# Two experts' short last tiles share one tile in a routed FFN with a convolution attention

## The chip, the cores and the metric

The kernel runs on 1 core of a Trainium2 chip. The metric is the device time of one execution, in microseconds (us). Three timed executions of the kernel before gave 527.24, 525.31 and 526.32 us; their median is 526.32 us.

## The reference, cut to what matters

The input x is 4 x 1024 tokens of 256 elements. After a layer norm, two branches are added to x:

```python
xn = layernorm(x)
x = x + attn(xn, W_A, W_V, W_O, b_O) + ffn(xn, router_w, w1, w2)

# attn: 16 heads; z = softmax over positions of xn @ W_A.T; each head is a causal
# convolution of its 16 columns of values by z, then W_O and b_O
roll = zp[:, :, (i - j) % S] * (j <= i)
out = einsum('bhij,bjhd->bihd', roll, v)

# ffn: 8 experts, top 2 of each token, all tokens computed in the reference
probs = softmax(xn @ router_w.T);  topk_vals, topk_idx = top_k(probs, 2)
for eid in range(8):
    w = sum(where(idx == eid, vals, 0))
    out += w[:, None] * (gelu(x_flat @ w1[eid].T) @ w2[eid].T)
```

Each expert has 256 x 1024 weights W1 and 1024 x 256 weights W2. The kernel computes only the top 2 experts of each token: 8192 token rows in all. The routing of the reference's inputs, counted from the reference itself, gives the experts 0 to 7 these rows: 948, 1102, 1015, 1132, 1005, 1013, 1000, 977.

## The kernel before, in words

**Preparation.** Rows of x are loaded and normalised, written to a table in HBM (`xn_table`: 256 elements and the 8 gate values of a token), and turned; logits, values and softmax numerators follow. VectorE then routes: top 2 by two rounds of maximum and scan, rows per expert (a product with ones on TensorE, `counts`), and, in steps that each wait for the one before (`step`), the place of every routed row. Experts are ordered by their number of rows, most first. Each holds ceil(rows / 256) tiles of TS = 256 rows, one expert behind the other: `e[0]` is its number of tiles, `e[2]` its first tile, `e[3]` its first place. A place is split into a column (128 places each, `colA`) and a row (`colR`). For four blocks of 16 columns of tokens, `one_hots` compares the column with an iota (`oha`), the row with an iota (`ohr`), and multiplies `oha` by the token number (`ohv`); TensorE's `list_block` multiplies `ohr` by `ohv` into the list of token numbers by place, of NCOL = 78 columns. VectorE turns it into `idt` (`list_done`), with pad rows where no token stands, and then makes the tables by tile: the expert of each tile (`tei`), the one-hot for its gates (`teoh`) and the number of tiles used, up to NTILE = 39. Until the list is there, TensorE computes values (`values`, `minus_hi`) with the list blocks in between.

**GpSimd's order.** Normalising half of the rows, then (after `gates_done`) eight DMAs that write the gates into `xn_table` (L450), then waits for these and for the list, then `gather(0)`, `gather(1)`, `next_rows(2)`, and the tiles. Both its gathers (L401) and its scatters (L426, which add y to out in HBM) are indirect DMAs that it issues itself.

**The tiles.** For each tile n: TensorE multiplies W1 (48 products of 128 x 128 weights with 256 columns: 8 chunks c of H, 2 of D, and 3 for the high and low halves in bf16), ScalarE computes gelu twice (L589, L590), VectorE the low half (L1070), TensorE multiplies W2 (3 x 8 products for each half m of 128 rows, into 256 columns), VectorE scales by the gate (L1092, y), GpSimd scatters y. In the tiles 1 to 26 TensorE also does the attention's convolutions, in 4 to 30 the output projections (L759, L768), whose rows GpSimd adds (L445). In tile n GpSimd first gathers the rows of tile n+3 (`next_rows`: it waits until tile n+2's rows have been used, because one buffer `xs` holds them, L411 to L412), then scatters. The rows of tile n+2 are split (L526, L1033) and turned by DMA transposes that SyncE issues (L342) in tile n. Tiles 0 to 31 always run; 32 to 38 stand in nested branches on the number of tiles used. A scatter of tile n waits for all of tile n-1; VectorE's y of tile n waits until the scatters of tile n-1 have landed.

The product that the change splits:

```python
o = ps_h[q][:, (c % 2) * TS:(c % 2 + 1) * TS]
for k in range(KD):
    for wl, xl in ((0, 0), (0, 1), (1, 0)):
        ins = nc.tensor.matmul(o, w1s[:, e, wl, k, c * P:(c + 1) * P], xT[:, n % 2, xl, k, :], ...)
```

## Time and profile before

| | |
|---|---|
| median of three executions | 526.32 us |
| the profiled execution | 526.96 us |
| its span in the profile | 525.1 us |
| PE (TensorE) busy | 506.6 us, 96% |
| DVE (VectorE) busy | 269.5 us, 51% |
| ACT (ScalarE) busy | 259.9 us, 49% |
| POOL (GpSimd) busy | 238.7 us, 45% |
| W1 products (L789) | 1632, that is 34 tiles of 48 |
| gathers (L401) / scatters (L426) | 74 / 68 |

Times in the views are us from the start of the span. The profiled execution's own time is 1.86 us longer than its span. A row of the timeline has start, duration, engine, line, operation, what is written and read with the shape, how many instructions were merged, and in brackets how long the engine was idle before and who ended that. Matmuls overlap in the pipeline, so their cost is the distance from start to start.

### The profile page before, as it was taken

The numbers are of one execution on the slowest core, as the hardware profiler recorded it, in microseconds if no ns is written. First come the engines' busy times: TensorE is split into PE (matmuls) and PEld (weight loads), VectorE is DVE, ScalarE is ACT, GpSimd is POOL, SyncE is SP. The second block draws the span as 40 slices with busy tenths as digits, with TensorE's granted clock in tenths as the row PEclk, the third lists the DMA queues.
The fourth block names the chain that finished last, engine by engine and source line by source line (L and its number), as shares of the span: only waits on it lengthen the run. The fifth ranks groups of instructions, "written<-read, shape, count | busy, mean of one in ns | idle before, by whom it ended". The sixth has DMA issues, their size and how long they took to land.

```text
span 525.1 us, 13882 instructions
## 1 busy us (share of the span) xinstructions
PE 506.6 (96%) x4982; PEld 449.4 (86%) x4982; DVE 269.5 (51%) x559; ACT 259.9 (49%) x486; POOL 238.7 (45%) x191
## 2 busy tenths in 40 slices
PE   8899989999999999999999999999999999999992
PEld 7678779999899999999999999999999998888881
DVE  6679955455444444544444445444454544444440
ACT  4957755444344444444444444444444444444540
POOL 3504224444436353635363535454454546555533
PEclk9999999999999999999999999999999999999997
DMA  9994887999979888998898989898999756555543
GB/s 284 433 315 108 270 287 165 265 245 253 216 155 217 162 229 139 190 216 204 157 195 202 199 160 204 193 210 161 182 198 189 134 117 124 89 85 82 87 68 64
DMA packets 93058, 97.86 MB, mean 186 GB/s; under 512 B 41456, under 2 KB 72048, under 8 KB 92912
## 3 DMA queue, kind: packets, MB, share of 16 engines
q1 hardware_dynamic: 74912, 69.48, 52.5%
q0 software_dynamic: 18080, 27.45, 32.4%
q8 instruction: 48, 0.79, 0.6%
q14 instruction: 18, 0.15, 0.2%
HBM read 70.26 MB, written 22.45 MB: 177 GB/s over the span
## 4 chain that ended last, share of the span: by engine, by line
PE 88%; DVE 6%; issue 1%; DMA 1%; ACT 1%; POOL 1%; DVEq 0%; ACTq 0%; POOLq 0%
PE bank L789 34%; PE bank L816 11%; PE bank L818 11%; PE bank L817 11%; PE bank L705 6%; PE bank L768 6%; PE bank L708 3%; PE bank L717 2%; PE bank L759 2%; DMA x_sorted<-xn_table,list 1%; PE bank L622 1%; DVE onehot_r L988 1%; PE bank L632 0%; POOL x_sorted L401 0%; DVE onehot_v L991 0%
## 5 line engine op out<-in xcount | busy, mean ns | idle before, releaser
L789 PE MATMUL bank<-xT_split,w1s 128*128 128x256 bf16 x1632 | 184.4, 273 | 0.2 <-issue 0.2
L589 ACT ACTIVATE gelu<-bank 128x512 f32<-128x512 f32 x136 | 81.2, 597 | 205.7 <-PE bank L789 205.5
L789 PEld LDWEIGHTS bank<-xT_split,w1s 128*128 x1632 | 159.3, 98 | 18.7 <-issue 0.3
L1070 DVE TENSOR_TENSOR gelu_lo<-gelu,gelu_hi 128x512 bf16<-128x512 f32 x136 | 94.2, 692 | 122.2 <-ACT gelu_hi L590 122.2
L401 POOL DMA_INDIRECT x_sorted<-xn_table,list x74 | 88.4, 1195 | 145.8 <-DVE gate L1045 118.9
L816 PE MATMUL bank<-w2s,gelu_hi 128*128 x544 | 148.3, 273 | 0.0
L818 PE MATMUL bank<-w2s,gelu_lo 128*128 x544 | 148.3, 273 | 0.0
L817 PE MATMUL bank<-w2s,gelu_hi 128*128 x544 | 148.3, 273 | 0.0
L426 POOL DMA_INDIRECT out<-y,list x68 | 111.8, 1644 | 54.1 <-DMA out<-attn_rows 27.3
L590 ACT ACTIVATE gelu_hi<-bank 128x512 bf16<-128x512 f32 x136 | 80.6, 592 | 0.0
L1092 DVE TENSOR_SCALAR y<-bank,gate 128x256 f32<-128x256 f32 x68 | 32.6, 481 | 70.6 <-PE bank L818 61.2
L817 PEld LDWEIGHTS bank<-w2s,gelu_hi 128*128 128x128 bf16 x544 | 53.2, 98 | 9.0
L816 PEld LDWEIGHTS bank<-w2s,gelu_hi 128*128 128x128 bf16 x544 | 53.3, 98 | 7.3 <-issue 0.8
L818 PEld LDWEIGHTS bank<-w2s,gelu_lo 128*128 128x128 bf16 x544 | 53.2, 98 | 6.1
L445 POOL DMA_DIRECT2D out<-attn_rows x16 | 21.1, 1320 | 51.0 <-DMA out<-y,list 48.2
L705 PE MATMUL bank<-v_split,toeplitz 128*128 128x256 bf16 (+7 forms) x384 | 41.3, 225 | 0.0
L708 PE MATMUL bank<-v_split,toeplitz 128*128 128x128 bf16 (+7 forms) x384 | 39.2, 195 | 0.0
L768 PE MATMUL bank<-w_o,attn_outT 128*128 128x256 f32 x128 | 34.1, 394 | 0.0
L705 PEld LDWEIGHTS bank<-v_split,toeplitz 128*128 128x128 bf16 x384 | 32.9, 98 | 1.4 <-issue 0.6
L708 PEld LDWEIGHTS bank<-v_split,toeplitz 128*128 128x128 bf16 x384 | 32.3, 97 | 0.3
L654 PE MATMUL bank<-w_v,xnT 128*128 128x256 f32 x128 | 30.5, 382 | 0.0
L654 PEld LDWEIGHTS bank<-w_v,xnT 128*128 128x128 f32 x128 | 23.9, 190 | 3.8
(130 smaller groups left out, 464.7 us busy)
## 6 DMA issues: line engine op xcount, KB each, us to landing
toeplitz<-z_reversed SPq DMA_DIRECT2D x32, 1024.0 KB
w_stage<-w1T SPq DMA_DIRECT2D x16, 512.0 KB, 5.0
w_stage<-w2T SPq DMA_DIRECT2D x16, 512.0 KB, 5.9
x_normed<-x SPq DMA_DIRECT2D x8, 512.0 KB, 7.0
xn_table<-x_normed SPq DMA_DIRECT2D x8, 512.0 KB, 13.0
out<-attn_rows POOLq DMA_DIRECT2D x16, 256.0 KB
x_sorted<-xn_table,list POOLq DMA_INDIRECT x74, 6.3
xT_split<-x_halves SPq DMA_TRANSPOSE x68
```

The costliest lines, as they stand in the source:

```text
L401: nc.gpsimd.indirect_dma_start(out=rows_of(n)[:, m, :], out_offset=None, in_=xn_dram[:, :], in_offset=bass.IndirectOffsetOnAxis(ap=idt[:, ...
L426: nc.gpsimd.indirect_dma_start(out=out[:, :], out_offset=bass.IndirectOffsetOnAxis(ap=idt[:, 2 * n + m:2 * n + m + 1], axis=0), in_=y[:, m ...
L589: nc.scalar.activation(act[:, q % 2, :], ps_h[q][:, :], ACT.Gelu)
L590: nc.scalar.activation(gh[:, 2 * q:2 * q + 2, :].rearrange("p c n -> p (c n)"), ps_h[q][:, :], ACT.Gelu).then_inc(gelu_done, 1)
L705: nc.tensor.matmul(ps_c[:, :, k:NJ, c], tz[:, j % 2, h, 0, t], v[:, :, HG * j + h, 0:NJ - k, :].rearrange("p l j d -> p l (j d)"), start=( ...
L708: ins = nc.tensor.matmul(ps_c[:, 0, k:NJ, c], tz[:, j % 2, h, 1, t], v[:, 0, HG * j + h, 0:NJ - k, :], start=False, stop=(k == NJ - 1), sk ...
L768: ins = nc.tensor.matmul(ps_o[o], aoT[:, o, c, :], wo[:, c, :], start=(c == 0), stop=(c == KD - 1))
L789: ins = nc.tensor.matmul(o, w1s[:, e, wl, k, c * P:(c + 1) * P], xT[:, n % 2, xl, k, :], start=(k == 0 and wl + xl == 0), stop=(k == KD - ...
L816: nc.tensor.matmul(ps_y[m], hi, w2s[:, e, c, D:2 * D], start=(c == 0), stop=False)
L817: nc.tensor.matmul(ps_y[m], hi, w2s[:, e, c, 0:D], start=False, stop=False)
L818: ins = nc.tensor.matmul(ps_y[m], lo, w2s[:, e, c, 0:D], start=False, stop=(c == KH - 1))
L1070: nc.vector.tensor_tensor(gl[:, 2 * q:2 * q + 2, :].rearrange("p c n -> p (c n)"), act[:, q % 2, :], gh[:, 2 * q:2 * q + 2, :].rearrange(" ...
```

## The change: what it does

NTILE goes from 39 to 38, NCOL from 78 to 76. VectorE marks, for each expert, whether its last tile holds at most 128 rows (at least 128 of its 256 places are pads); of those experts it takes the one with the largest and the one with the smallest end (`ends`). If there are two such experts, their last tiles go to tile 31 (`MIX`): the one half of 128 places belongs to one, the other to the other, and the other tiles move up. The number of tiles used is then the sum over the experts less one. If there are none or only one, tile 31 stays empty and the number is the sum plus one. GpSimd works out the labels of tiles and of columns (`labels`, 12 steps ahead of the eight writes of gates); VectorE's column one-hots read these labels in place of the iota and now stand behind the row one-hots. In tile 31 TensorE loads a second expert number and multiplies W1 in 96 products of 128 columns; GpSimd's second scatter waits for the first, since a token may be in both halves. Rows of tiles from 33 on are gathered into two buffers of their own in the toeplitz matrices' place.

```diff
-NTILE = (2 * TOK) // TS + NE - 1
+NTILE = (2 * TOK) // TS + NE - 2
+MIX = MAYBE - 1
+FAR = 99.0
+        xs2 = sb("x_sorted2", [P, 2, 2, ROW], F32, [cursor[0]])
         def rows_of(n):
+            if n > MAYBE:
+                return xs2[:, n % 2]
             return xs1 if n == 1 else xs
...
             def next_rows(n):
...
-                else:
+                elif n <= MAYBE:
                     pool.wait_ge(gate_done, n)
                     pool.wait_ge(xlo_done, n)
+                elif n <= MAYBE + 2:
+                    pool.wait_ge(conv_done, NU)
+                else:
+                    pool.wait_ge(gate_done, n - 1)
+                    pool.wait_ge(xlo_done, n - 1)
                 gather(n)
             def tile(n, convs, projs):
...
+                    if m == 1 and n == MIX:
+                        pool.wait_ge(acc_out, 16 * (acc_before(n) + 1))
...
+            def labels():
+                pool.wait_ge(starts_done, 1)
+                step(nc.gpsimd.tensor_tensor(ends[:, 2:3], ends[:, 0:1], ends[:, 1:2], ALU.add))
+                step(nc.gpsimd.tensor_scalar(ends[:, 2:3], ends[:, 2:3], 0.5, FAR, ALU.is_lt, ALU.mult))
+                step(nc.gpsimd.tensor_tensor(ends[:, 3:4], ends[:, 0:1], ends[:, 2:3], ALU.add))
+                step(nc.gpsimd.tensor_tensor(ends[:, 2:3], ends[:, 2:3], ends[:, 1:2], ALU.subtract))
+                rest = cf[:, C_S:C_S + NTILE + 1]
+                for i in range(2):
+                    step(nc.gpsimd.tensor_scalar(lab[:, 1, :], rest, ends[:, 2 + i:3 + i], None, ALU.is_ge))
+                    step(nc.gpsimd.tensor_tensor(lab[:, 0, :], lab[:, 1, :], rest, ALU.add))
+                    rest = lab[:, 0, :]
+                step(nc.gpsimd.tensor_copy(lab[:, 0, MIX:NTILE + 1:NTILE - MIX], ends[:, 2:4]))
+                for m in range(2):
+                    step(nc.gpsimd.tensor_scalar(colL[:, :, m], lab[:, 0, 0:NTILE], 2.0, float(m - 2), ALU.mult, ALU.add))
+                nc.gpsimd.tensor_scalar(colL[:, MIX, 1:2], ends[:, 3:4], 2.0, -2.0, ALU.mult, ALU.add
+                                        ).then_inc(labels_done, 1)
+            labels()
             pool.wait_ge(gates_done, 1)
...
(TensorE, tile)
+                half = [e, pe.value_load(tei[0:1, NTILE:NTILE + 1], min_val=0, max_val=NE - 1)] if n == MIX else [e, e]
...
+                        for m in range(2 if n == MIX else 1):
+                            rows = slice(m * P, (m + 1) * P) if n == MIX else slice(0, TS)
+                            for k in range(KD):
+                                for wl, xl in ((0, 0), (0, 1), (1, 0)):
+                                    ins = nc.tensor.matmul(o[:, rows], w1s[:, half[m], wl, k, c * P:(c + 1) * P],
+                                                           xT[:, n % 2, xl, k, rows],
...
(VectorE, behind e[2])
+            step(nc.vector.tensor_tensor(e[6], e[2], e[0], ALU.add))
+            step(nc.vector.scalar_tensor_tensor(e[7], e[0], float(TS), ps_cnt[:, 0:NE], ALU.mult, ALU.subtract))
+            step(nc.vector.scalar_tensor_tensor(last[:, 0], e[7], float(P), e[6], ALU.is_ge, ALU.mult))
+            step(nc.vector.tensor_scalar(last[:, 1], e[7], float(P), -FAR, ALU.is_lt, ALU.mult))
+            step(nc.vector.tensor_tensor(last[:, 1], last[:, 1], e[6], ALU.subtract))
+            nc.vector.tensor_reduce(ends[:, 0:2], last[:, :, :], AX.X, ALU.max).then_inc(starts_done, 1)
...
(VectorE, one_hots)
-                nc.vector.tensor_tensor(pairs(oha[:, u % 2]), iota(C_IA, NCOL), per_row(colA[:, k], NCOL),
+                nc.vector.tensor_tensor(pairs(ohr[:, u % 2]), labelled(ch[:, C_IR:C_IR + P], P), per_row(colR[:, k], P),
+                                        ALU.is_equal).then_inc(rows_done, 1)
+                if u == 0:
+                    v.wait_ge(labels_done, 1)
+                nc.vector.tensor_tensor(pairs(oha[:, u % 2]), labelled(flat(colL), NCOL), per_row(colA[:, k], NCOL),
                                         ALU.is_equal).then_inc(cols_done, 1)
-                nc.vector.tensor_tensor(pairs(ohr[:, u % 2]), iota(C_IR, P), per_row(colR[:, k], P),
-                                        ALU.is_equal).then_inc(rows_done, 1)
                 v.wait_ge(cols_done, u + 1)
...
(VectorE, tables by tile, behind the list: e[6] no longer here)
+            step(nc.vector.tensor_reduce(c[0][:, 0:1], e[0], AX.X, ALU.add))
+            step(nc.vector.tensor_scalar(c[0][:, 1:2], ends[:, 3:4], FAR, -2.0, ALU.is_lt, ALU.mult))
+            step(nc.vector.scalar_tensor_tensor(tef[:, NTILE + 1:NTILE + 2], c[0][:, 1:2], 1.0, c[0][:, 0:1],
+                                                ALU.add, ALU.add))
```

The W2 products and the gates of tile 31 take their expert by half in the same way.

## Rows read from the trace of the kernel before

**Rows 1.** The page's costliest groups: W1's matmuls and their weight loads.

```profile
L789 PE MATMUL bank<-xT_split,w1s 128*128 128x256 bf16 x1632 | 184.4, 273 | 0.2 <-issue 0.2
L789 PEld LDWEIGHTS bank<-xT_split,w1s 128*128 x1632 | 159.3, 98 | 18.7 <-issue 0.3
```

**Rows 2.** Busy by stretch: bounds, length, PE, PEld, DVE, ACT, POOL, clock, DMA, GB/s.

```profile
96.00:482.90 386.90, 386.31 (x3875) 347.61 (x3873) 187.78 (x347) 184.90 (x347) 186.97 (x133) 1.00 0.90 179
```

**Rows 3.** The chain that ended last, tiles 32 and 33: start, duration, what.

```profile
493.59 5.24 PE bank L789 x48
...
504.25 5.25 PE bank L789 x48
```

**Rows 4.** Timeline of GpSimd from tile 30's last DMA to the end.

```profile
488.12 1.32 POOL L445 DMA_DIRECT2D out<-attn_rows  x1 [2.73 <-DMA out<-y,list]
...
512.74 1.01 POOL L401 DMA_INDIRECT x_sorted<-xn_table,list  x1 [4.55 <-DVE gate L1045]
...
515.33 1.62 POOL L426 DMA_INDIRECT out<-y,list  x1 [0.30 <-issue]
517.25 1.57 POOL L426 DMA_INDIRECT out<-y,list  x1 [0.30 <-issue]
```

**Rows 5.** Timeline of VectorE in tiles 32 and 33.

```profile
501.66 0.48 DVE L1092 TENSOR_SCALAR y<-bank,gate 128x256 f32<-128x256 f32 x1
...
512.05 0.17 DVE L1045 TENSOR_REDUCE gate<-gate 128x2 f32<-128x16 f32 x1
...
514.94 0.48 DVE L1092 TENSOR_SCALAR y<-bank,gate 128x256 f32<-128x256 f32 x1 [2.13 <-PE bank L818]
```

**Rows 6.** Timeline of VectorE in the routing and behind it.

```profile
40.62 0.17 DVE L930 CAST per_expert<-per_expert_i 128x8 f32<-128x8 int32 x1
40.83 0.17 DVE L932 SCALAR_TENSOR_TENSOR per_expert<-bank,const_f 128x8 f32<-128x8 f32 x1
...
41.80 0.16 DVE L938 SCALAR_TENSOR_TENSOR per_expert<-per_expert,bank 128x8 f32<-128x8 f32 x1
...
46.74 0.79 DVE L986 TENSOR_TENSOR onehot_a<-const_h,place_col 128x1248 f16<-128x1248 f16 x1
47.45 1.22 DVE L988 TENSOR_TENSOR onehot_r<-const_h,place_row 128x2048 f16<-128x2048 f16 x1
48.59 0.80 DVE L991 TENSOR_TENSOR onehot_v<-onehot_a,const_h 128x1248 f16<-128x1248 f16 x1
49.30 0.80 DVE L986 TENSOR_TENSOR onehot_a<-const_h,place_col 128x1248 f16<-128x1248 f16 x1
...
70.03 0.69 DVE L1029 TENSOR_TENSOR xT_split<-bank,xT_split 128x512 bf16<-128x512 f32 x1 [2.15 <-ACT xT_split L520]
```

**Rows 7.** The chain through the last two list blocks.

```profile
55.87 0.75 PE bank L679 x16
...
58.64 0.60 PE bank L679 x16
59.27 0.25 DVE list_f L1004
```

**Rows 8.** Timeline of GpSimd around the routing.

```profile
24.48 1.09 POOL L387 TENSOR_SCALAR x_normed<-x_normed,rstd,minus_mean_rstd 128x256 f32<-128x256 f32 x2 [1.52 <-DVE minus_mean_rstd L852]
...
40.60 6.04 POOL L450 DMA_DIRECT2D xn_table<-route_t  x8 [14.57 <-DVE route_t L923]
60.94 1.14 POOL L401 DMA_INDIRECT x_sorted<-xn_table,list  x1 [14.30 <-DVE list L1006]
...
65.07 1.96 POOL L401 DMA_INDIRECT x_sorted<-xn_table,list  x1 [0.30 <-issue]
```

**Rows 9.** The page's DMA issues: the gates' writes, KB each, us to landing.

```profile
xn_table<-route_t POOLq DMA_DIRECT2D x8, 16.0 KB, 2.1
```

**Rows 10.** Timeline of TensorE: a list block of 78 columns and its follower.

```profile
52.14 0.75 PE L679 MATMUL bank<-onehot_v,onehot_r 128*128 128x78 f16 x16
52.73 1.96 PE L654 MATMUL bank<-w_v,xnT 128*128 128x256 f32 x8
```

More of the change, by code:

```diff
@@ L150, in build @@
         colR = sb("place_row", [P, 2 * NT, 2], F16, zone)
+        colL = sb("column_label", [P, NTILE, 2], F16, zone)
+        lab = sb("tile_label", [P, 2, NTILE + 1], F32, zone)
+        last = sb("last_tile", [P, 2, NE], F32, zone)
+        ends = sb("mixed_end", [P, 4], F32, zone)
         assert zone[0] <= gl_at, (zone[0], gl_at)
@@ L218, in build @@
             "route rsub_done route_exp mask_done gates_done cnt_done order_done")
+        starts_done, label, labels_done = sems("starts_done label labels_done")
         cols_done, ohv_done, rows_done, listmm_done, list_done, tiles_done = sems(
@@ L262, in rows_of @@
         def rows_of(n):
+            if n > MAYBE:
+                return xs2[:, n % 2]
             return xs1 if n == 1 else xs
         def rows_wait(eng, n):
-            eng.wait_ge(*((g1_in, 32) if n == 1 else (g_in, 32 * max(n, 1))))
+            if n > MAYBE:
+                eng.wait_ge(g2_in[n % 2], 32 * ((n - MAYBE + 1) // 2))
+            elif n == 1:
+                eng.wait_ge(g1_in, 32)
+            else:
+                eng.wait_ge(g_in, 32 * max(n, 1))
         def added_in(u):
@@ L375, in _ @@
             sp.wait_ge(tiles_done, 1)
[L376 removed]
+            used = sp.value_load(tei[0:1, NTILE + 1:NTILE + 2], min_val=2 * TOK // TS, max_val=NTILE)
             with ExitStack() as nest:
@@ L446, in add_rows, with step @@
                                     accum_op=ALU.add).then_inc(acc_out, 16)
+            done = [0]
+            def step(ins):
+                done[0] += 1
+                ins.then_inc(label, 1)
+                pool.wait_ge(label, done[0])
+            def labels():
[15 more added lines that the diff above has]
+            labels()
             pool.wait_ge(gates_done, 1)
@@ L786, in tile @@
                         o = ps_h[q][:, (c % 2) * TS:(c % 2 + 1) * TS]
-                        for k in range(KD):
-                            for wl, xl in ((0, 0), (0, 1), (1, 0)):
-                                ins = nc.tensor.matmul(o, w1s[:, e, wl, k, c * P:(c + 1) * P], xT[:, n % 2, xl, k, :],
-                                                       start=(k == 0 and wl + xl == 0),
-                                                       stop=(k == KD - 1 and wl == 1))
+                        for m in range(2 if n == MIX else 1):
[4 more added lines that the diff above has]
+                                                           xT[:, n % 2, xl, k, rows],
+                                                           start=(k == 0 and wl + xl == 0),
+                                                           stop=(k == KD - 1 and wl == 1))
                     ins.then_inc(g1_done, 1)
@@ L925, in _ @@
             v.wait_ge(cnt_done, 1)
-            e = [e8[:, i, :] for i in range(7)]
+            e = [e8[:, i, :] for i in range(8)]
             key, before, held_by = (e64[:, i, :, :] for i in range(3))
@@ L972, in pairs, with labelled @@
                 return rows.rearrange("p k (c h) -> p k c h", h=2)
-            def iota(at, n):
-                return pairs(ch[:, at:at + n].unsqueeze(1).to_broadcast([P, KB, n]))
+            def labelled(row, n):
+                return pairs(row.unsqueeze(1).to_broadcast([P, KB, n]))
             def per_row(col, n):
```

55 lines of the change are left out of this document (28 added, 27 removed).

## The prediction

> **What bounds the kernel now.** I read the busy times by stretch first, then the chain that ended last, then the timelines of VectorE and GpSimd at both ends of the run, where TensorE is not alone on the chain. [...] The W1 group counts 1632 products, 34 tiles of 48 [rows 1]. The tiles with no attention work follow each other at 504.25 - 493.59 = 10.66 us [rows 3]: 96 products of 256 columns, each half (48) in 5.24 us, that is 109.2 ns each, and some 0.2 us of waiting for the last gelu. Ahead of the tiles the chain lies on VectorE's routing steps, two list blocks on TensorE, the list and the first gather [rows 6, 7]: whatever is added to VectorE's steps between the counts and the list moves all the rest. Behind the last product the end is VectorE's y, GpSimd's scatter and its landing [rows 4, 5].
>
> **Does the change fire?** The reference's inputs give the experts 948, 1102, 1015, 1132, 1005, 1013, 1000 and 977 rows, hence 4+5+4+5+4+4+4+4 = 34 tiles, as the trace has. Exactly two last tiles hold at most 128 rows: 1102 - 1024 = 78 and 1132 - 1024 = 108. They share tile 31, and 33 tiles run.
>
> **1. One tile less.** Tiles 32 and 33 hold no attention work, the moved tiles (numbers 4 and 9 by expert order) only shift labels, and convolutions, projections and weight pieces stay at their tile numbers. So one bare tile goes: -10.66 us [rows 3].
>
> **2. The mixed tile.** 48 products of 256 columns become 96 of 128. No row has W1 at 128 columns. The list block has 16 products of 78 columns and starts its follower 52.73 - 52.14 = 0.59 us later, 36.9 ns each [rows 10], with a fresh weight matrix each time. On a line from 78 columns at 36.9 to 256 at 109.2 ns, 128 columns cost 57.2 ns; 96 of them take 5.49 us against 5.24: +0.25. Below, at half a 256-column product, it is 0. Above, if each of the 96 had to wait for its whole weight load of 98 ns [rows 1], it is 9.41 - 5.24 = +4.2. I take +0.2, since the 78-column row already shows that the loads of 98 ns overlap. TensorE's second expert number is read by its sequencer while products are queued; the same read opens every tile now, with no gap above 0.2 us. At 0; at most 0.2.
>
> [...]
>
> **3. VectorE's steps ahead of the list.** Five waited steps on 128x8 are added, each 40.83 - 40.62 = 0.21 us from start to start [rows 6], and a reduction of 16 elements whose follower does not wait, about 0.1: +1.1 us. Their bounds are 5 x 0.16 = 0.8 (durations alone) and 1.4. In the one-hots the row comparison now comes first and the column comparison is followed at once by the product that waits for it. Before, a block took 49.30 - 46.74 = 2.56 us: 0.71, 1.14 and 0.71 from start to start [rows 6], the ends overlapped. Now it is 1.14, then 0.79 + 0.04 for the waited pair less 0.02 for two columns fewer, then 0.70: 2.65, +0.1 a block. The last list block follows the block before it through 0.75 + 1.8 + 0.2 us of TensorE's own work (58.64 - 55.87 [rows 7]) while its one-hots were ready at about 58.2, so the fourth +0.1 is hidden: +0.3. Together +1.4 us, bounds 0.8 and 2.0. TensorE's values after the list, the Toeplitz loads and the first gather hang on the same steps and shift with them. The tables behind the list get about one step longer; VectorE waits 2.15 us before it splits tile 0 [rows 6], which hides it.
>
> **4. GpSimd's labels.** Twelve small operations, each waiting for the one before, of 1 to 38 elements. The trace has none. The nearest is L387: two of 256 elements in 1.09 us, 0.55 each [rows 8], which with 0.1 for the wait gives 12 x 0.65 = 7.8 us above; at VectorE's 0.2 a step it is 2.4. I take 0.3 each, 3.6 us. Their cover: from the place of the new steps (41.80) to the first one-hots (46.74) VectorE has 4.94 us of other work, and the row one-hots add 1.14 [rows 6]: 6.1 us. So 3.6 is hidden, and at 7.8 VectorE waits 1.7.
>
> **5. The eight writes of gates** stood at 40.60 to 46.64, 0.75 each, landing 2.1 us after issue [rows 8, 9]. They now stand behind the labels: labels start at about 41.8 + 1.1 = 42.9 and end at 46.5, the writes at 52.5, landed at 54.7. GpSimd looks for them when the list is ready, 60.94 + 1.4 = 62.3: 7.6 us of cover. They now lie beside VectorE's 16-bit one-hots. The cost of an issue there is bounded below by 0.75 and above by the slowest indirect issue beside VectorE's weight splits, 1.96 [rows 8]: then 46.5 + 15.7 + 2.1 = 64.3, that is +2.0. I take 0.
>
> On that neighbourhood the trace shows a gather issue of 1.96 against 1.14 us a moment before [rows 8], and the eight writes at 0.75 each beside fp32 steps of two tensors. [...]
>
> **6. GpSimd's end.** The last tile's gather now waits for the tile before, not for this tile's gate. Before, y was done at 514.94 + 0.48 = 515.42, but two gathers stood from 512.74 to 515.02, both scatters behind them, the last from 517.25 [rows 4, 5]. After, the last scatter follows y by about the 0.5 us that the gather at 512.74 stood behind its gate (512.22): 515.9 on the old scale, -1.3 us. The mixed tile's new wait: GpSimd is free at 489.44 [rows 4], gathers until 492.0, issues the first half's scatter at 492.3, which lands 4.3 us after its start (1.57 of issue and 2.73 of wait ahead of L445 [rows 4]); the second is issued at 496.6 and lands at 500.9. VectorE's next y, at 501.66 [rows 5], needs it: 0.8 us of cover. Were it late, TensorE would not wait, since its last W2 products ask only for tile 31's y; the last scatter is 2 us further covered. At 0.
>
> **Sum.** -10.66 + 0.2 + 1.4 + 0 + 0 - 1.3 = -10.4 us. Against the profiled execution, 526.96 (span 525.1 and 1.86 around it), that is 516.6; the profiled one lies 0.64 above the median of 526.32, so the median goes to 515.9. The small costs set at nothing can only add; I say 516.1.
>
> **The rivals.**
> *A: weight loads set the pace at 128 columns.* Each product of the mixed tile would cost up to 98 ns: +4.2 instead of +0.2, 520.1; half-way, 518. For it: W1's loads last 98 ns [rows 1], longer than 57. Against: the list block at 36.9 ns. 5%.
> *B: GpSimd's new work comes onto the chain.* Labels at 0.65 a step hold VectorE 1.7 us, the writes at 1.96 each then end at 42.9 + 7.8 + 15.7 + 2.1 = 68.5 against 64.0: 4.5 more. Both together +6.2, 522.3; the likelier partial cases +1 to +3, 517 to 519. For it: nothing in the trace shows such small steps on GpSimd, nor writes beside 16-bit one-hots. Against: 0.75 in all eight. 18%.
> *C, the other side: the mix does not fire* (a wrong comparison or label). Then tile 31 is an empty one and the number used is 34 + 1 = 35: +10.66 and the +1.4 of VectorE, -1.3 at the end: 537.1. It decides by the count of pads, at least 128 in two experts; the counts give 178 and 148, so 2%.
> *D: only the end is not shortened,* because the scatter waits for something else in the last tile, such as the mixed tile's late landing: 517.4. 10%.
>
> **How the numbers follow.** The forecast has 65%, A 5%, B 18%, C 2%, D 10%. Executions differ by 1 us to either side. The range of 514.8 to 519.2 leaves out the far part of A and B, C, and a gain above 11.5 us. What the measurement can tell from no change is about 0.3%, 1.6 us. All but C are more than 1.6 us below 526.32: faster 0.97, same 0.01, slower 0.02.
>
> **What would show it.** There are 66 scatters, and W1 has 32 x 48 products of 256 columns and 96 of 128; the mixed tile's W1 stretch lasts 5.3 to 5.6 us (A: 7 to 9.4); the column one-hots follow the row one-hots without idle time (B: a wait for GpSimd); the first gather starts near 62.3 (B: later, behind the gates' landing); the first W1 product at 71.14 + 1.4; the last scatter starts within 0.6 us of y. I am wrong if 35 tiles run, or if the start moves by more than 2.5 us.

## The result, and the profile after

The changed kernel takes 520.17 us, the median of 6 runs (518.49 to 522.20); the kernel before took 526.37 beside it (6 runs). The ratio is 0.988, with a 95% interval of 0.986 to 0.989. The change is faster, clear of the noise though by little over 1%: 6.2 us instead of some 10.2 (516.1 was forecast from 526.32), and 520.17 lies above the forecast range of 514.8 to 519.2.

The profiled execution took 519.82 us with a span of 518.0, against 526.96 and 525.1: 7.1 us less, where 10.4 were forecast. The page's W1 group answers to [rows 1], and a stretch of the windows to [rows 2]:

```profile
L844 PE MATMUL bank<-xT_split,w1s 128*128 128x256 bf16 (+1 forms) x1632 | 181.9, 270 | 1.0 <-issue 0.9
```
```profile
97.00:483.00 386.00, 385.41 (x3867) 346.86 (x3865) 187.49 (x347) 184.77 (x347) 186.10 (x132) 1.00 0.88 179
```

1632 is 32 x 48 + 96: 33 tiles ran, so the change fires. The long middle is as before: TensorE is busy for 385.41 of 386.00 us at a granted clock of 1.00, where it was 386.31 of 386.90 [rows 2]. The difference from the forecast lies at its two ends. The timeline of TensorE from the mixed tile on (start, duration, then the idle time ahead of it in brackets):

```profile
483.42 8.35 PE L844 MATMUL bank<-xT_split,w1s 128*128 128x128 bf16 x96
...
497.93 0.61 PE L844 MATMUL bank<-xT_split,w1s 128*128 128x256 bf16 x4 [0.74 <-issue]
```

The 96 products of 128 columns take 8.35 us, 87 ns each. The forecast had 5.24 + 0.2 = 5.44, and the 48 products of 256 columns that they replace took 5.24 [rows 3]. And ahead of tile 32 there is an idle 0.74 us that no wait explains ("issue"). The sequencer's reads from the table of tiles, of the kernel after and of the one before (queue, how often, durations in ns, first and last start):

```profile
L824 PEldq TENSOR_LOAD <-tile_place x5: 399/519/705, 443.4 to 496.9; - x5
...
L306 PEldq TENSOR_LOAD <-tile_place x1: 307/307/307, 496.1 to 496.1; - x1
```
```profile
L289 PEldq TENSOR_LOAD <-tile_place x1: 297/297/297, 491.5 to 491.5; - x1
```

VectorE at the start, which answers to [rows 6, 7]:

```profile
41.69 0.17 DVE L994 TENSOR_TENSOR per_expert<-per_expert 128x8 f32<-128x8 f32 x1
...
42.69 0.17 DVE L1000 TENSOR_REDUCE mixed_end<-last_tile 128x2 f32<-128x16 f32 x1
...
42.97 0.45 DVE L1003 TENSOR_TENSOR rank<-mask_prefix,per_expert 128x256 f32<-128x256 bf16 x1
43.45 1.08 DVE L1005 TENSOR_TENSOR rank_of<-onehot,rank 128x512 f32<-128x512 f32 x1
...
47.57 1.21 DVE L1049 TENSOR_TENSOR onehot_r<-const_h,place_row 128x2048 f16<-128x2048 f16 x1
48.87 0.79 DVE L1053 TENSOR_TENSOR onehot_a<-column_label,place_col 128x1216 f16<-128x1216 f16 x1
...
61.12 0.24 DVE L1071 SCALAR_TENSOR_TENSOR list<-bank,list_f 128x76 uint32<-128x76 f32 x1
```

The five new steps and the reduction (L994 to L1000) start from 41.69 to 42.69, 0.20 us apart. The last list step starts at 61.12, where it started at 59.81 before: +1.3. GpSimd at the start, which answers to [rows 8]:

```profile
42.95 0.19 POOL L483 TENSOR_TENSOR mixed_end<-mixed_end 128x1 f32<-128x1 f32 x1 [17.04 <-DVE mixed_end L1000]
...
43.61 0.99 POOL L485 TENSOR_TENSOR mixed_end<-mixed_end 128x1 f32<-128x1 f32 x1
44.68 0.19 POOL L486 TENSOR_TENSOR mixed_end<-mixed_end 128x1 f32<-128x1 f32 x1
...
47.67 1.17 POOL L496 TENSOR_SCALAR column_label<-mixed_end 128x1 f16<-128x1 f32 x1
48.78 6.08 POOL L502 DMA_DIRECT2D xn_table<-route_t  x8
62.26 1.07 POOL L418 DMA_INDIRECT x_sorted<-xn_table,list  x1 [7.40 <-DVE list L1071]
```

The twelve labels take 48.84 - 42.95 = 5.9 us. Two of them are long: L485 takes 0.99 where L483 and L486, of the same form, take 0.19, and L496 takes 1.17. GpSimd at the end, which answers to [rows 4]:

```profile
488.78 1.30 POOL L470 DMA_DIRECT2D out<-attn_rows  x1 [2.83 <-DMA out<-y,list]
490.38 1.06 POOL L418 DMA_INDIRECT x_sorted<-xn_table,list  x1 [0.30 <-issue]
491.75 0.99 POOL L418 DMA_INDIRECT x_sorted<-xn_table,list  x1 [0.30 <-issue]
495.38 1.64 POOL L451 DMA_INDIRECT out<-y,list  x1 [2.64 <-DVE y L1161]
500.46 1.58 POOL L451 DMA_INDIRECT out<-y,list  x1 [3.44 <-DMA out<-y,list]
502.34 1.12 POOL L418 DMA_INDIRECT x_sorted<-xn_table,list  x1 [0.30 <-issue]
503.76 0.97 POOL L418 DMA_INDIRECT x_sorted<-xn_table,list  x1 [0.30 <-issue]
506.94 1.61 POOL L451 DMA_INDIRECT out<-y,list  x1 [2.21 <-DVE y L1161]
509.56 1.57 POOL L451 DMA_INDIRECT out<-y,list  x1 [1.01 <-DVE y L1161]
```

No gather stands between y and the last two scatters any more. The last one starts 509.56 - 497.93 = 11.63 us behind the last tile's first product; before it was 517.25 [rows 4] less 504.08 (in TensorE's timeline), 13.17.

The two spans differ by 7.1 us, and these parts account for it (the measured 10.66 is what is left of the 14.51 us from the mixed tile's first product to tile 32's when the 3.11 and the 0.74 are taken off):

| part | forecast | measured |
|---|---|---|
| a tile less | -10.66 | -10.66 |
| W1 of the mixed tile | +0.2 | +3.1 (8.35 - 5.24) |
| gap ahead of tile 32 | 0 to 0.2 | +0.74 |
| first W1 product of tile 0 | +1.4 | +0.7 (71.84 against 71.14) |
| last tile's first product to last scatter | -1.3 | -1.55 |
| last scatter's start to the end of the span | 0 | +0.6 (8.4 against 7.85) |
| sum | -10.4 | -7.1 |

### The profile page after: what moved, and what is told of

Its sections match the earlier page's. It is cut to its first block, busy times and chain, and to the rows that moved or that the text cites. A ratio compares the mean times of both kernels' runs of the same rounds, so it can differ in the third digit from the quotient of the medians.

```text
span 518.0 us, 13760 instructions
## 1 busy us (share of the span) xinstructions
PE 499.0 (96%) x4934; PEld 441.6 (85%) x4934; DVE 266.4 (51%) x557; ACT 254.8 (49%) x477; POOL 236.9 (46%) x199
## 4 chain that ended last, share of the span: by engine, by line
PE 88%; DVE 5%; POOL 2%; issue 1%; DMA 1%; ACT 1%; POOLq 0%; DVEq 0%
PE bank L844 34%; PE bank L872 11%; PE bank L874 11%; PE bank L873 11%; PE bank L757 6%; PE bank L820 6%; PE bank L760 3%; PE bank L769 2%; PE bank L811 2%; DMA x_sorted<-xn_table,list 1%; PE bank L674 1%; POOL out L451 1%; PE bank L684 0%; DVE onehot_v L1056 0%; DVE onehot_r L1049 0%
## 5 line engine op out<-in xcount | busy, mean ns | idle before, releaser
L844 PE MATMUL bank<-xT_split,w1s 128*128 128x256 bf16 (+1 forms) x1632 | 181.9, 270 | 1.0 <-issue 0.9
L641 ACT ACTIVATE gelu<-bank 128x512 f32<-128x512 f32 x132 | 78.8, 597 | 203.8 <-PE bank L844 203.8
L844 PEld LDWEIGHTS bank<-xT_split,w1s 128*128 x1632 | 156.4, 98 | 20.3 <-issue 1.5
L1139 DVE TENSOR_TENSOR gelu_lo<-gelu,gelu_hi 128x512 bf16<-128x512 f32 x132 | 91.4, 692 | 126.7 <-ACT gelu_hi L642 126.7
L418 POOL DMA_INDIRECT x_sorted<-xn_table,list x72 | 86.7, 1205 | 135.4 <-DVE gate L1114 113.1
L872 PE MATMUL bank<-w2s,gelu_hi 128*128 x528 | 143.9, 273 | 0.0
L874 PE MATMUL bank<-w2s,gelu_lo 128*128 x528 | 143.9, 273 | 0.0
L873 PE MATMUL bank<-w2s,gelu_hi 128*128 x528 | 143.9, 273 | 0.0
L451 POOL DMA_INDIRECT out<-y,list x66 | 107.1, 1623 | 56.2 <-DMA out<-attn_rows 27.0
L642 ACT ACTIVATE gelu_hi<-bank 128x512 bf16<-128x512 f32 x132 | 78.2, 592 | 0.0
L873 PEld LDWEIGHTS bank<-w2s,gelu_hi 128*128 128x128 bf16 x528 | 51.6, 98 | 8.9
L872 PEld LDWEIGHTS bank<-w2s,gelu_hi 128*128 128x128 bf16 x528 | 51.7, 98 | 6.7 <-issue 0.3
```

What stands on the lines that cost most here:

```text
L418: nc.gpsimd.indirect_dma_start(out=rows_of(n)[:, m, :], out_offset=None, in_=xn_dram[:, :], in_offset=bass.IndirectOffsetOnAxis(ap=idt[:, ...
L451: nc.gpsimd.indirect_dma_start(out=out[:, :], out_offset=bass.IndirectOffsetOnAxis(ap=idt[:, 2 * n + m:2 * n + m + 1], axis=0), in_=y[:, m ...
L641: nc.scalar.activation(act[:, q % 2, :], ps_h[q][:, :], ACT.Gelu)
L642: nc.scalar.activation(gh[:, 2 * q:2 * q + 2, :].rearrange("p c n -> p (c n)"), ps_h[q][:, :], ACT.Gelu).then_inc(gelu_done, 1)
L844: ins = nc.tensor.matmul(o[:, rows], w1s[:, half[m], wl, k, c * P:(c + 1) * P], xT[:, n % 2, xl, k, rows], start=(k == 0 and wl + xl == 0) ...
L872: nc.tensor.matmul(ps_y[m], hi, w2s[:, half[m], c, D:2 * D], start=(c == 0), stop=False)
```

## The experiments

| kernel | register instructions in W1 | W1, us | in W2 | lead, us | gap, us |
|---|---|---|---|---|---|
| before (tile 31, 48 products) | 32 of three operations | 5.24 | 16 | 2.1 | 0 |
| the change, e10 | 64 of three | 8.35, 8.37 | 32 | 1.1, 2.1 | 0.74, 0.55 |
| e1 | none | 5.5 | none | 2.1 | 0 |
| e2 | 32 of three | 5.5 | 16 | 2.1 | 0 |
| e3 | 96 of three | 12.67 | 32 | 1.1 | 0.61 |
| e4 | 16 of three, 48 of one | 7.81 | 32 | 1.0 | 0.74 |
| e5 | 32 of six | 5.52 | 32 | 1.2 | 0.78 |
| e6, e9, e11, e12 | 32 of six | 5.5 | 16 | 2.1 | 0 |
| e7 | 32 of six | 5.52 | 16 | 2.1 | 0.34 |
| e8 | 32 of six | 5.52 | 16 | 2.1 | 0.13 |

Each result has the kernel before beside it on the same chip: 526.37 us for the change, 527.24 (7 runs) for e1 to e4, 527.28 (9) for e5 to e8, 526.71 (9) for e9 to e12. The ratio is to that one, and between batches it compares better than the time. The forecast, 516.1 of 526.32, is a ratio of 0.981.

| kernel | us | runs, from to | ratio | interval |
|---|---|---|---|---|
| the change | 520.17 | 6, 518.49 to 522.20 | 0.988 | 0.986 to 0.989 |
| e1, fixed places | 515.96 | 4, 515.62 to 516.53 | 0.979 | 0.977 to 0.980 |
| e2, one expert | 516.87 | 1 | | |
| e3, own addresses | 524.37 | 1 | | |
| e4, eight bases | 519.57 | 4, 519.21 to 520.32 | 0.986 | 0.984 to 0.987 |
| e5, W1 in pairs | 517.64 | 4, 516.43 to 518.28 | 0.981 | 0.979 to 0.983 |
| e6, W1 and W2 in pairs | 518.01 | 5, 516.06 to 520.24 | 0.981 | 0.979 to 0.984 |
| e12, e6 again | 517.74 | 5, 517.03 to 518.14 | 0.983 | 0.981 to 0.984 |
| e7, e6 with one late buffer | 517.54 | 4, 517.00 to 517.71 | 0.981 | 0.979 to 0.983 |
| e8, W1 pairs in every tile | 519.79 | 4, 518.02 to 521.32 | 0.986 | 0.984 to 0.989 |
| e9, e6 with the mix in tile 29 | 517.59 | 5, 516.31 to 520.08 | 0.982 | 0.980 to 0.985 |
| e10, the change with the mix in tile 29 | 519.18 | 5, 518.27 to 521.52 | 0.986 | 0.983 to 0.988 |
| e11, e7 with the mix in tile 29 | 516.95 | 5, 516.39 to 518.02 | 0.982 | 0.980 to 0.983 |

### e1: fixed places

```diff
-half = [e, pe.value_load(tei[0:1, NTILE:NTILE + 1], ...)] if n == MIX else [e, e]
+half = [0, 1] if n == MIX else [e, e]
```

> Tile 31 takes its weights at the fixed places 0 and 1 (where its two experts stand with these inputs) instead of by two numbers read from the table: the same 96 products of 128 columns for W1, but no address is worked out in a register. Theory S (TensorE's sequencer sets the pace: 64 register instructions stand between the 96 products): W1 of the mixed tile falls from 8.35 us to 5.3 to 5.6, the 0.74 us of idle time ahead of tile 32's W1 goes to 0, and the span shrinks by 3.5 to 3.8 us against the changed kernel (about 514.3 against 518.0). Theory L (the weight loads set the pace at 128 columns, some 87 ns a product): W1 stays at 8.35 us and the span at 518.

Measured: 515.96 us. The costliest groups by shape of e1, and then of the change (count | busy us, mean ns of one | idle ahead):

```profile
L844 PE MATMUL bank<-xT_split,w1s 128*128 128x256 bf16 x1536 | 173.6, 273 | 0.2 <-issue 0.2
L844 PE MATMUL bank<-xT_split,w1s 128*128 128x128 bf16 x96 | 5.5, 219 | 0.0
```
```profile
L844 PE MATMUL bank<-xT_split,w1s 128*128 128x256 bf16 x1536 | 173.6, 273 | 0.9 <-issue 0.9
L844 PE MATMUL bank<-xT_split,w1s 128*128 128x128 bf16 x96 | 8.3, 224 | 0.1
```

The same 96 products with the same 96 weight loads take 5.5 us when their addresses are constants, the 57 ns apiece of the forecast, and the gap ahead of tile 32 is gone. The rival of the weight loads falls. The change with this price taken away has the time that was forecast (516.1), or by the ratio a little less (0.979 for 0.981).

### e2: one expert for both halves

The second half is multiplied with the first half's expert, so its own expert is left out.

```diff
-half = [e, pe.value_load(...)] if n == MIX else [e, e]
+half = [e, e]
-for m in range(2 if n == MIX else 1):
-    for k in range(KD):
-        for wl, xl in ((0, 0), (0, 1), (1, 0)):
+for k in range(KD):
+    for wl, xl in ((0, 0), (0, 1), (1, 0)):
+        for m in range(2 if n == MIX else 1):
```

The small products of the convolution stand 0.02 to 0.03 us from start to start in the trace of before, which the expectation takes as 0.028 us of the sequencer; its 0.088 us is an estimate from that, (8.35 - 96 x 0.028) / 64:

```profile
66.46 0.19 PE L705 MATMUL bank<-v_split,toeplitz 128*128 128x64 bf16 x1
66.49 0.18 PE L708 MATMUL bank<-v_split,toeplitz 128*128 128x32 bf16 x1
66.52 0.18 PE L705 MATMUL bank<-v_split,toeplitz 128*128 128x32 bf16 x1
66.54 0.17 PE L708 MATMUL bank<-v_split,toeplitz 128*128 128x16 bf16 x1
```

> Tile 31 uses the first of its two experts for both halves, and the halves stand innermost, so that two to four products share one address: 96 products of 128 columns and 32 register instructions instead of 64 (the second half's numbers are those of the wrong expert). Theory S, at 0.028 us a product of the sequencer's time (the small products of the convolution) and 0.088 a register instruction (what 8.35 us leave): 2.7 + 2.8 = 5.5 us for W1. Theory L: 8.35 us.

Measured: 516.87 us, W1 of the tile in 5.5 us and no gap, though these addresses come from a register. Its 32 register instructions among 96 products don't show, no more than the 32 among 48 of an ordinary tile. So it is their number, not that they are there. (This is one execution, as e3 is; the reading rests on the profile's rows, not on the time.)

### e3: more of them

```diff
+own = [pe.value_load(tei[0:1, i:i + 1], ...) for i in (n, NTILE)] if n == MIX else [e, e]
-w1s[:, half[m], wl, k, c * P:(c + 1) * P]
+w1s[:, (own if xl else half)[m], wl, k, c * P:(c + 1) * P]
```

`own` holds the same two numbers in other registers, so that no two neighbours share an address: 96 register instructions for 96 products in the built program.

> Tile 31 with an address of its own for every one of its 96 products (the products with the low half of x take it from two further reads of the same numbers): 96 register instructions instead of 64, products and weights the same. Theory S: 2.7 + 96 x 0.088 = 11.1 us for W1, and the time is 2.8 us longer than the changed kernel's. Theory L: 8.35 us, no change.

Measured: 524.37 us. By shape:

```profile
L846 PE MATMUL bank<-xT_split,w1s 128*128 128x256 bf16 x1536 | 173.6, 273 | 0.8 <-issue 0.8
L846 PE MATMUL bank<-xT_split,w1s 128*128 128x128 bf16 x96 | 12.6, 227 | 1.0 <-issue 1.0
```

32, 64 and 96 register instructions give 5.5, 8.3 and 12.6 us with the same array work. 8.3 / 64 and 12.6 / 96 are both 0.13 us, and (12.6 - 8.35) / 32 is 0.13 again, so the products themselves add nothing to it that can be seen; 0.088 and 11.1 us had been expected. By this price an estimate for 32 is 4.2 us, below the array's 5.5, so that it doesn't show, and the same 4.2 lies below the 5.24 of an ordinary tile. The two further reads stand ahead of W1, where 0.99 us of idle time is new; the gap ahead of tile 32 is 0.61 here.

### e4: cheaper addresses

The two prices of an addition in the expectation, 0.03 and 0.044 us, are a third and a half of e2's 0.088, estimates that no run had shown. The diff leaves out W2, whose tensors and products are changed in the same way.

```diff
-w1s = sb("w1s", [P, NE, 2, KD, H], BF16)
+w1s = {(wl, k): sb(f"w1s_{wl}{k}", [P, NE, 2 * KD * H], BF16, [w1_at + 2 * (wl * KD + k) * H])
+       for wl in range(2) for k in range(KD)}
-w1s[:, half[m], wl, k, c * P:(c + 1) * P]
+w1s[wl, k][:, half[m], c * P:(c + 1) * P]
```

> W1 and W2 of all experts lie where they lay, but are declared as four tensors each (by high and low part and by half), so that most addresses are one addition to an address already worked out: in the mixed tile's W1 16 three-step register instructions and 48 additions instead of 64 three-step ones. Same 96 products, same output. Theory S with a cost by steps: W1 falls to 5.5 (additions at 0.03 us) to 6.2 us (at 0.044), the idle time ahead of tile 32 to 0 to 0.5, and the time to 2 to 3.5 us under the changed kernel's 520.2: about 517. Theory S with one price for any register instruction: W1 stays at 8.35. Theory L: 8.35.

Measured: 519.57 us, W1 in 7.8 us (0.12 each), the gap again 0.74. Simpler arithmetic helps W1 by 0.5 us (7.81 for 8.35), where 2 to 3 had been expected of a price by steps; the price goes almost wholly by the instruction.

### e5 and e6: half as many, in the changed kernel itself

```diff
 for k in range(KD):
+    if n == MIX:
+        for wl in range(2):
+            pe.lower_val((half[m] * (2 * KD * H) + ((wl * KD + k) * H + c * P)) * 2
+                         + (w1_at + 2 * (P - 1)))
```
```diff
 for c in range(KH):
+    if n == MIX:
+        for l in (D, 0):
+            pe.lower_val((half[m] * (KH * 2 * D) + (c * 2 * D + l)) * 2 + w2_at)
```

> The addresses of W1's weights in tile 31 are asked for in pairs ahead of the three products that use them, so that one register instruction works out two: 32 instead of 64 among the same 96 products, for any two experts. Theory S with a price by instruction (about 0.1 us each, from 12.6 us at 96 and 8.35 at 64, and additions that cost as much as three-step ones): W1 takes 5.5 us as with one expert. W2 keeps its 32 additions, so some idle time stays ahead of tile 32, 0.3 to 0.8 us. Time 516.3 to 517. If the price goes by the steps inside an instruction instead: W1 stays near 8.3 us and the time near 520.

> As before, and W2's addresses in tile 31 in pairs too (16 register instructions instead of 32). Theory S: the idle time ahead of tile 32 goes to 0 as with fixed places, the time is that of fixed places, 515.7 to 516.3. By a rival in which the idle time belongs to the branch and the read of the number of tiles alone: it stays at 0.74 us and the time at 516.7.

Measured: e5 517.64, e6 518.01 us. By shape, e5 and then e6:

```profile
L848 PE MATMUL bank<-xT_split,w1s 128*128 128x256 bf16 x1536 | 173.7, 273 | 1.0 <-issue 1.0
L848 PE MATMUL bank<-xT_split,w1s 128*128 128x128 bf16 x96 | 5.5, 219 | 0.0
```
```profile
L848 PE MATMUL bank<-xT_split,w1s 128*128 128x256 bf16 x1536 | 173.6, 273 | 0.2 <-issue 0.2
L848 PE MATMUL bank<-xT_split,w1s 128*128 128x128 bf16 x96 | 5.5, 219 | 0.0
```

Both have W1 at the forecast's 5.5 us, for any two experts, and the ratio of the forecast (0.981). Their times had been expected at 516.3 to 517 and 515.7 to 516.3. In e5 the gap stays (0.78); in e6, where W2's register instructions are halved too, it is gone. W2's products of 256 columns hide theirs, by the same price an estimate of 4.2 of 5.25 us, but the sequencer's lead is smaller behind them, and the read of the number used then shows. The lead follows W2's count in every profiled execution: 1.0 to 1.2 us in the four kernels with 32 register instructions in the W2 ahead of the read (the change, e3, e4, e5), 2.1 in before and in those with 16 or none (e1, e2, e6, e7, e9 to e12; about the same in e8). The lead isn't all of it: a gap also comes with the full lead where a read takes long. In e7 the read of the number used took 915 ns instead of some 300, and the gap is 0.34 us; in e10 (below) the read of the expert behind it took 1157, and the gap is 0.55:

```profile
L306 PEldq TENSOR_LOAD <-tile_place x1: 298/298/298, 496.5 to 496.5; - x1
L824 PEldq TENSOR_LOAD <-tile_place x1: 1157/1157/1157, 497.5 to 497.5; - x1
```

e6 did not become faster than e5 by losing the gap: in its profiled execution (520.24 us) something else ends later. VectorE's timeline of e6 at the last tile, and the landing that it waits for (from the issue of a DMA until its data have arrived) on the chain:

```profile
503.52 0.17 DVE L1121 TENSOR_REDUCE gate<-gate 128x2 f32<-128x16 f32 x1
508.48 0.88 DVE L1168 TENSOR_SCALAR y<-bank,gate 128x256 f32<-128x256 f32 x2 [4.79 <-DMA out<-y,list]
```
```profile
501.69 6.69 DMA out<-y,list
```

Both y of the last tile wait for the mixed tile's second scatter, issued at 501.69 and landed 6.7 us later.

### e7 and e8: the late rows in one buffer; pairs in every tile

e7 is e6 with the rows of the tiles from 33 on in the one buffer `xs`, each gather behind the gate of the tile before its own, as before the change; e8 asks for W1's addresses in pairs in all tiles.

```diff
-if n > MAYBE:
-    return xs2[:, n % 2]
...
```
```diff
-if n == MIX:
-    for wl in range(2):
+for wl in range(2):
```

> The version with pairs in both, but with the rows of all late tiles gathered into the one buffer again, each gather behind the gate of the tile before its own, as in the kernel before. It measures what the two late buffers give. By step 6 of the prediction: the last scatter starts 1.3 us later behind y, time 1.3 us above the version with pairs in both. Rival: GpSimd's chain of landings behind the mixed tile's serial scatters, now up against the end, makes it 2.5 us or more; or the late buffers give nothing, 0.

> W1's addresses in pairs in every tile. In the tiles of 256 columns TensorE's array needs 0.109 us a product and the sequencer had time left; so Theory S expects no gain beyond the version with pairs in tile 31 alone: 515.5 to 516.3. A gain of more than 0.5 us would say that the sequencer costs time in ordinary tiles as well, at the few places where it starts late behind a wait.

Measured: e7 517.54, e8 519.79 us. e7 against e6 (and e12): the two buffers, worth 1.3 us by the prediction, bring nothing that can be measured once W1 is fast. e8 brings nothing either (it was expected at 515.5 to 516.3), as theory S has it for tiles that hide their register instructions; its profiled execution has the mixed tile's W1 at 5.5 us, and an addition of attention rows that took 7.0 us to land, on the chain.

### e9 to e12: where the spread comes from

Single executions of these kernels lie up to 4 us apart. Theory G: the mixed tile's two scatters, which must stand one behind the other, are too near to the end. In e9 (e6), e10 (the change) and e11 (e7) the mixed tile is tile 29. e12 is e6 once more.

```diff
-MIX = MAYBE - 1
+MIX = MAYBE - 3
```

> The version with pairs in W1 and W2, and the mixed tile is tile 29 instead of 31. Theory G: with the mixed tile next to last, its two scatters one behind the other end in a chain of landings (the row addition of tile 30, first half, second half, VectorE's y of the last tile), which at times takes longer than TensorE's last tile and spreads the runs from 516.1 to 520.2. Two tiles earlier, tiles of 12.7 and 10.7 us follow that take the delay up: 515.3 to 516.2 us, the runs within about 1 us, and the last scatter within 12 us of the last tile's first W1 product. Rival: the spread belongs to slow landings anywhere near the end, then 516 to 520 again.

> The changed kernel with the mixed tile as tile 29 and nothing else: 64 register instructions stay among W1's 96 products. Theory S: W1 of the mixed tile takes 8.3 us again, but the 0.74 us of idle time ahead of the branched tile goes, because the tiles between give the sequencer its lead back; with theory G the end is prompt as well. Together 2.8 us above the version with pairs at tile 29, about 518.5. If the 8.35 us came from tile 31's neighbourhood, W1 would be near 5.5 here.

> Pairs, mixed tile 29, and the rows of all late tiles in the one buffer, as before the change. It prices step 6 where the mixed tile no longer disturbs the end: the last two scatters stand behind the last gather again. By the prediction +1.3 us above the version with two late buffers; by the profiles (13.2 us from the last tile's first W1 product to the last scatter, against 11.6) +1.5. If the two late buffers themselves cause the slow landings: no slower, or faster.

> The version with pairs in W1 and W2 and the mixed tile 31 once more, beside the three at tile 29 on the same chip: by theory G again 516 to 520 us with a spread of several us, and at least 1 us slower in the median than with tile 29.

Measured: e9 517.59 us (3.8 us from lowest to highest), e10 519.18 (3.3), e11 516.95 (1.6), e12 517.74 (1.1). In e10 W1 of the mixed tile is again at 8.3 us, at another place in the order, as theory S has it; its gap was expected to go and is 0.55, by the slow read above. e11, expected 1.3 to 1.5 us above e9, is 0.6 below it, within the noise. G falls: with tile 29 the spread of e9 is no smaller, nor is its median clear of e12's. In the profiled executions of e9 and e10 it is the attention rows of tile 30 whose landing is long (6.2 and 6.7 us), and the last scatters hang on it. Nor does it belong to a kernel, since e6 and e12 are one kernel with 4.2 and 1.1. The chain of e12 ahead of its end:

```profile
490.37 4.74 DMA out<-attn_rows
...
495.90 3.93 DMA out<-y,list
...
500.62 4.31 DMA out<-y,list
...
505.02 0.50 DVE y L1168
...
507.71 1.57 POOL out L451
```

Here the end hangs on three landings, each waiting for the one before: attention rows, the mixed tile's first scatter, its second. The last of them takes 4.31 us here and 6.69 in e6, and the last scatter starts at 507.71 against 511.16. Such landings are on the chain in the profiled executions of e1, e2, e5 to e10 and e12, and in none of before, the change, e3, e4 and e11. What makes a landing long stays open. The kernels with one late buffer ranged over 0.7 and 1.6 us, those with two over 0.9 to 4.2, in 4 to 6 runs each; that the gathers issued right behind a scatter delay it would fit, but it wasn't tried, and e1, e4 and e12, with two buffers, ranged over no more than 1.1.

## Why the prediction was wrong

**The step that failed is 2, the mixed tile.** Its term was +0.2 us with bounds of 0 and +4.2; it measured 3.1. The line of 36.9 ns at 78 columns to 109.2 at 256 gave 57 ns for the array's work, and e1, e2, e5 and e6 confirm it: 5.5 us. What was missed is the other stream that a product needs. The list block's products, the row behind the estimate [rows 10], have constant addresses; W1's don't. A nearer row stood in the trace of before, a convolution's product of 128 columns, whose follower starts 0.05 us behind it, and it has a constant address too:

```profile
66.31 0.22 PE L705 MATMUL bank<-v_split,toeplitz 128*128 128x128 bf16 x1
66.36 0.19 PE L708 MATMUL bank<-v_split,toeplitz 128*128 128x64 bf16 x1
```

So the rows were right for the array and said nothing of the sequencer. The ordinary tile's trace can't show it, because there, by theory S, the 32 register instructions (4.2 us by the price of e3, an estimate) are hidden under 5.24 of products; halving the columns halved the cover and doubled their number. Counting the instructions that TensorE's queue has besides matmuls in the stretch would have raised the question, though no row of before prices one.

**The sequencer's read, "at 0; at most 0.2",** measured 0.74. The sentence took it from the ordinary tiles that nothing shows at a tile's opening. But from the read of the number used, over the branch on it, to the first product it takes 1.8 us, and before this was covered by a lead of 2.1. That lead was a resource that the change used up: it is 1.0 to 1.2 us wherever the W2 ahead of the read has 32 register instructions and 2.1 elsewhere, and e5 and e6 differ in nothing else. These two terms, 2.9 and 0.5 to 0.7 us over the forecast, are larger than the whole miss of 3.2 us in the profiled execution (the median misses by 4.1, with 516.1 forecast). e1, without both, came to 515.96, and its profiled execution bears the sum out by its terms, for -10.4 in all: the start moved by 1.7 us (1.4 forecast; step 3 below), from the mixed tile's first product to the last tile's it is 10.71 (10.86), and the last scatter is 1.55 us nearer (1.3).

**Step 1, a tile less,** holds: W1's count is 1632 = 32 x 48 + 96, and from the mixed tile's first product to the last tile's it is 14.51 us, the 10.66 of [rows 3] with 3.11 and 0.74 added.

**Step 3, VectorE's steps:** +1.3 us at the list for +1.4. At the first W1 product only 0.7 arrived in the profiled execution. The first gather landed in 5.7 us after 6.3 before, which is 0.6 of it; in the profiled executions of the experiments tile 0's first W1 product starts between 71.1 and 73.4. In five of them (e1, e3, e6, e10, e12) it isn't the first gather at all that the chain goes through, but the load of the Toeplitz matrices, of 10.3 to 10.8 us, as in e1:

```profile
60.48 10.31 DMA toeplitz<-z_reversed
```

The prediction had this load shift with the same steps, but not as a second path of nearly the same length. Right in mechanism for the profiled execution, with a landing's chance on top.

**Step 4, the labels:** at 5.9 us they cost more than the 3.6 of the forecast and use up the cover of 6.1. The column one-hots start at 48.87, 0.03 behind the last label, and 1.30 us behind the row one-hots where it is 1.13 or 1.14 in the other three blocks: some 0.16 us already shows, and any more would have. Most are at 0.2 to 0.5 us, but L485 (0.99) started 0.16 us behind VectorE's 1.08 us product of two tensors (L1005) and ended with it, and L496 (1.17) likewise began 0.1 behind the row one-hots (L1049). Both thus stand beside a VectorE instruction that reads two tensors, and last about as long as it does. That VectorE holds GpSimd up there is an estimate from these two rows and not shown as the cause: no run takes VectorE's instructions away. In these rows it meets two computing steps and not the writes of step 5.

**Step 5, the eight writes:** 6.08 us for eight at their new place, as 6.04 before [rows 8], beside 16-bit one-hots. They end at 54.9 and nobody waits. Of rival B only the 0.16 us above occurred.

**Step 6, GpSimd's end:** -1.55 us for -1.3, by the forecast's reason. The last scatter follows y (508.80 + 0.48) by 0.28. The mixed tile's second scatter, issued at 500.46, is late for nobody: put on the scale of before (tile 32 starts 4.3 us later than in [rows 3]) that is 496.1, near the 496.6 expected. But the slow W1 and the gap had given it 3.85 us. Without them, in e12 (lines below), it is issued at 500.62 though tile 32 starts 2.7 us sooner, since its first scatter waits for an attention row addition to land, which the forecast had not counted:

```profile
495.90 1.64 POOL L451 DMA_INDIRECT out<-y,list  x1 [1.23 <-DMA out<-attn_rows]
500.62 2.03 POOL L451 DMA_INDIRECT out<-y,list  x1 [3.08 <-DMA out<-y,list]
```

The second landing then stands on the chain ahead of the last tile's first y, and both last scatters follow back to back: the 0.8 us of cover is spent. It is the likely reason why two buffers for the late rows gain nothing beside a fast W1 (e7 against e12).

**The rivals and the chances.** A named the right place, and 520.1 as its time, but weight loads as its cause, and its +4.2 is not the 3.1 that W1 took: that the time comes out as 520.17 is luck. At 5% it was held small because a row with another kind of address spoke against it; against its own cause that row was right. B (but for the 0.16 us of step 4), C and D did not occur in the changed kernel. What D names, an end that waits for the mixed tile's late landing, came with a fast W1: in the profiled executions of e6, e8 and e12 the last scatter starts 15.6, 15.3 and 12.5 us behind the last tile's first W1 product, instead of 11.6. The range left out the upper bound of the one cost without any row; a bound of +4.2 us on the path of TensorE, against which stood only rows with constant addresses, should have stayed inside.

**The best version.** The change with addresses in pairs, the late rows in one buffer and the mix in tile 29 (e11) takes 516.95 us, ratio 0.982 to the kernel before, interval 0.980 to 0.983, against the changed kernel's 0.988. It is not told apart from e5, e7, e9 and e12. e1's 515.96 is bound to these inputs, since it fixes which two experts share the tile.

## What to carry to other kernels

When products get shorter, ask two streams for their price: the array's, by columns, and the sequencer's, by the instructions that prepare operands; an estimate from rows with constant addresses holds for constant addresses. A sequencer's lead over the work that it has handed out hides reads and branches only as far as it reaches (here 2.1 us covered the 1.8 from read to product, 1.0 to 1.2 left gaps of 0.61 to 0.78), so a step that eats the lead shows up later and elsewhere, as idle time with "issue" as its cause. And a cost whose upper bound no row of the same kind contradicts belongs inside the range.

## What was unexpected of the hardware

- The 96 products of W1 took 8.35 us with 64 register instructions among them (the change) and 12.67 with 96 (e3), 0.13 us an instruction, and hardly less where 48 of 64 only add (7.81 in e4). With 32 they took 5.5, no more than with none (e2 and e1), also where each works out two addresses that differ by a constant (5.52 in e5).
- Products of 128 columns with a weight load for each ran at 57 ns (5.5 us for 96 in e1), and the 96 weight loads of 98 ns, 9.4 us one behind the other, kept their part of TensorE busy for 5.4, so they overlap.
- From TensorE's read of a number in SBUF, over the branch on it, to the first product it took 1.8 us (the change), and 2.4 and 2.7 where a read took 0.9 and 1.2 us instead of 0.3 to 0.5 (e7, e10).
- GpSimd's sum of two 128x1 operands took 0.19 us when it started ahead of VectorE's product of two tensors (L483) or beside a reduction (L486), and 0.99 when it started 0.16 us behind such a product.
- The same scatter of one kernel landed in 4.31 us in one execution and in 6.69 in another.
